# One transformer block with routed experts: the third weight matrix's split moved one unit on the vector and scalar engines, the second expert's gather moved before a stage boundary

## Chip, cores and metric

The kernel runs on one core of a Trainium2 chip. The metric is the device time of one execution in microseconds (us); lower is better. The core has five engines that run their own instruction streams and wait for one another through semaphores: PE (TensorE, matrix products), DVE (VectorE), ACT (ScalarE), POOL (GpSimd, which also issues the indirect DMAs here) and SP (SyncE, which issues the plain DMAs).

## What is computed

The reference adds two sub-layers to `x` (2 x 2048 x 512, float32). The first is causal self-attention, cross-attention to a 128-row context and a dense layer, each with a layer norm. The second, with which the change deals, is a mixture of 32 experts over the 4096 tokens, plus one shared expert:

```
w, idx = _gate(xf, wg)                       # 4 of 32 experts per token
...
keep = pos < cap                             # cap = 640 rows per expert
...
xe = xp[buf_tok].reshape(E, cap, DIM)        # gather the rows of each expert
h = silu(einsum('ecd,edh->ech', xe, w1)) * einsum('ecd,edh->ech', xe, w3)
out = einsum('ech,ehd->ecd', h, w2) * buf_w.reshape(E, cap, 1)
y = zeros.at[buf_tok].add(out)               # scatter back
z = silu(xf @ sw1) * (xf @ sw3) @ sw2        # shared expert
return y + z
```

## The kernel before

The program is three blocks of engine programs, one after the other: preparation (`prepare`), attention with routing and the shared expert (`attend_and_tokens`), and the 32 experts (`experts`). At the end of a block every engine meets the others before any goes on; in the profile that shows as a wait for the sequencer at line 137 or 619.

**Precision.** Every expert product is made from two parts of each operand: a rounded `hi` and the rest `lo`, with three matmuls in place of one (lines 61 to 63). So each weight matrix that arrives from memory in `w_raw` is split: ACT copies it to `hi` (`split_hi`, line 305, 128 x 2048) and DVE subtracts to get `lo` (`split_lo`, line 309). Line 305 waits until the matrix has landed (`raw_loaded`), line 309 until `hi` is there (`raw_hi`), and SP's next load of that matrix (line 300) waits for the finished split (`raw_split`). Matrices 0 and 1 are w1 and w3, matrix 2 is w2.

**One expert** has up to 640 row slots in five tiles. A table made by the routing tells how full an expert is; each engine branches to code for a width of 640, 512 or 384 rows (`by_width`). The work of an expert goes in *units* (`units_of`). For 384 and 512 there are four units n = 0 to 3, one for each chunk of 128 hidden columns; for 640 each chunk is halved to 320 columns, so there are eight. `per_turn` is the number of units per chunk, 1 or 2.

PE, for each unit: where a chunk begins, it first *turns* one chunk of the **next** expert's rows, five 128 x 128 transposes (line 1370) into the PSUM banks `TURN` and the next; then it makes 24 matmuls for h (w1 and w3). After the last unit come the output matmuls with w2, 12 per tile. There is one pair of banks for a turned chunk, so before turn c PE waits until DVE is through with chunk c - 1 (`xT_split`).

ACT, for each unit: where a chunk begins, copy the turned chunk to `xeT_hi` (line 1440); `silu` of the finished unit (line 1446); copy the gate to `ge_hi` (line 1448). In the unit n = `per_turn` it then splits w2's hi part. After the last unit it makes the hi parts of the next expert's w1 and w3.

DVE, for each unit: `xeT_lo` of the turned chunk (line 1475), which frees the banks; `gate_e` (line 1480); `ge_lo` (line 1487). In the unit n = `per_turn` it then makes w2's lo part. After the last unit it multiplies and adds the output tiles into `yo` (line 1499), with the lo parts of the next w1 and w3 between.

POOL, for each expert e: gathers the present output rows into `yo` (line 1351), gathers the rows of expert e + 2 into `xe` (line 314) once expert e + 1's rows are all turned, and scatters the finished tiles (line 1360). Each is five indirect DMAs.

**At the boundary.** The rows of expert 0 are gathered at the end of `attend_and_tokens`, those of expert 1 by the first instruction of POOL in `experts`. PE first turns expert 0's four chunks into eight banks, ACT and DVE make `xeT_hi` and `xeT_lo` of each (lines 1428 and 1460), and PE's first unit waits for these and for expert 1's gathered rows. The second row buffer shares memory with the shared expert's first weight, which is free when all 32 hidden chunks of the shared expert are made (`sh_made`).

Of the kernel before, what the change touches and what calls it, by code (L numbers as in the profile page):

```python
# [15 lines left out]
B, S, D = 2, 2048, 512  # L16
C = D // P
# [3 lines left out]
G = S // GN  # L21
# [569 lines left out]
def attend_and_tokens(nc, k, ahead, norm_x, shared, shared_weights, x, W1, gamma, beta, b1, x1_dram, xn_dram, xnT_dram,  # L591
# [27 lines left out]
    with ExitStack() as ctx:  # L619
# [108 lines left out]
        @block.gpsimd  # L728
        def _(pool):
            pool.memset(zero[:], 0.0).then_inc(s["zeros_made"], 1)  # L730

            pool.iota(spare[:, :, 0], [[1, ST]], base=N, channel_multiplier=ST).then_inc(s["zeros_made"], 1)
            pool.memset(spare[:, :, 1], 0).then_inc(s["zeros_made"], 1)

            pool.memset(m["prefix"][:], 1.0).then_inc(s["tri_zero"], 1)
            pool.memset(m["ones"][:], 1.0).then_inc(s["tri_made"], 1)
            pool.memset(m["run"][:], 0.0).then_inc(s["tri_made"], 1)
            for i in range(E // 2):
                pool.memset(m["bit"][:, 2 * i:2 * i + 2], float(2 ** i)).then_inc(s["bits_made"], 1)

            pool.iota(spare_i[:], [[P * TOPK, GT], [1, TOPK]], base=E * CAP,
                      channel_multiplier=TOPK).then_inc(s["iotas_made"], 1)
            pool.iota(token_i[:], [[P, GT], [0, TOPK]], base=0, channel_multiplier=1).then_inc(s["iotas_made"], 1)

            in_tok = Tally(s["eps_added"])
            pool.wait_ge(s["tri_zero"], 1)

            pool.affine_select(out=m["prefix"][:], in_=m["prefix"][:], compare_op=ALU.is_gt, fill=0.0, base=0,
                               pattern=[[1, P]], channel_multiplier=-1).then_inc(s["tri_made"], 1)
            pool.wait_ge(s["zeros_made"], 3)  # L750
            for t in range(ST):
                pool.dma_start(xn_dram[N + t * P:N + (t + 1) * P, :], zero[:]).then_inc(s["spare_stored"], 16)
            for e in range(E):
                pool.dma_start(table[e * CAP:(e + 1) * CAP, :].rearrange("(p t) w -> p (t w)", p=P),
                               spare[:].rearrange("p t w -> p (t w)")).then_inc(s["spare_stored"], 16)
            for step, tokens in plan:
                if step in x_stats_at:
                    norm_x.rstd(pool, x_stats_at[step], k["neg_half"])
                for name, g in tokens:
                    if name.startswith("stats"):  # L760
                        n = int(name[5]) - 1
                        pool.wait_ge(s["var_ready"], 4 * g + n + 1)
                        ln_rstd(pool, m["rstd"][:], m["veps"][:], k["neg_half"][:], m["mv"],
                                EPS_X if n == 3 else EPS_H, in_tok, s["rstd_ready"])
                    if name.startswith("scatter"):
                        if name == "scatter0":
                            pool.wait_ge(s["slots_ready"], g + 1)
                            if g == 0:
                                pool.wait_ge(s["spare_stored"], 16 * (ST + E))
                        each = GT * TOPK // SCATTER_STEPS  # L770
                        for i in range(int(name[7:]) * each, (int(name[7:]) + 1) * each):
                            t, j = divmod(i, TOPK)
                            pool.indirect_dma_start(  # L773
                                out=table, out_offset=bass.IndirectOffsetOnAxis(ap=slot[:, t, j:j + 1], axis=0),
                                in_=pair[:, t, j, :], in_offset=None).then_inc(s["scattered"], 16)

            pool.wait_ge(ahead.s["slots_loaded"], 16)
            ahead.gather(pool, 0)

        @block.tensor  # L780
        def _(pe):
# [489 lines left out]
def experts(nc, k, ahead, shared, tiles, out):  # L1271
# [6 lines left out]
    with ExitStack() as ctx:  # L1278
# [61 lines left out]

        @block.gpsimd
        def _(pool):
            ahead.gather(pool, 1)
            pool.wait_ge(shared.s["y_stored"], 16 * B * G)
            pool.memset(yo[:], 0.0).then_inc(s["yo_zeroed"], 1)
            pool.wait_ge(s["yo_zeroed"], 1)
            for e in range(E):
                if e:
                    pool.wait_ge(s["scattered"], 16 * ST * e)
                for t in range(ST):  # L1350
                    pool.indirect_dma_start(  # L1351
                        out=yo[:, t, :], out_offset=None, in_=out,
                        in_offset=bass.IndirectOffsetOnAxis(ap=slots[:, e, t, 0:1], axis=0),
                        bounds_check=N - 1, oob_is_err=False).then_inc(s["y_gathered"], 16)
                if e + 2 <= E:
                    pool.wait_ge(s["turned"], C * (e + 2))
                    ahead.gather(pool, e + 2)
                for t in range(ST):
                    pool.wait_ge(s["o_ready"], ST * (e + 1) + t + 1)
                    pool.indirect_dma_start(  # L1360
                        out=out, out_offset=bass.IndirectOffsetOnAxis(ap=slots[:, e, t, 0:1], axis=0),
                        in_=yo[:, t, :], in_offset=None, bounds_check=N - 1, oob_is_err=False
                        ).then_inc(s["scattered"], 16)
            pool.wait_ge(s["scattered"], 16 * ST * E)
# [59 lines left out]
        @block.scalar  # L1424
        def _(act):
            for c in range(C):
                act.wait_ge(s["turned"], c + 1)
                act.copy(xT[0][:, 0, c, :], ps[:, 2 * c:2 * c + 2, :].rearrange("p k n -> p (k n)")[:, 0:CAP]
                         ).then_inc(s["xT_hi"], 1)

            def expert(e, width):
                units = units_of(width)
                by, per_turn = 2 * C // len(units), len(units) // C
                following = bass.ds((e + 1) & 1, 1)
                for n, (hc, cut) in enumerate(units):
                    w = cut.stop - cut.start
                    if n % per_turn == 0:
                        c = n // per_turn
                        act.wait_ge(s["turned"], e * C + C + c + 1)
                        act.copy(xT[0][:, following, c, :].rearrange("p a n -> p (a n)"),  # L1440
                                 ps[:, TURN:TURN + 2, :].rearrange("p k n -> p (k n)")[:, 0:CAP]
                                 ).then_inc(s["xT_hi"], 1)
                    act.wait_ge(s["h_made"], e * (2 * C) + by * (n + 1))
                    if n >= 2:
                        act.wait_ge(s["gated"], e * (2 * C) + by * (n - 1))
                    act.activation(sil[:, n % 2, 0:w], ps[:, 2 * (n % 3), 0:w], ACT.Silu).then_inc(s["silu_made"], by)  # L1446
                    act.wait_ge(s["gated"], e * (2 * C) + by * (n + 1))
                    act.copy(gs[0][:, hc, cut], gate[:, n % 2, 0:w]).then_inc(s["gate_hi"], by)
                    if n == per_turn:
                        ahead.split_hi(act, e, 2)  # L1450
                for m in range(2):
                    ahead.split_hi(act, e + 1, m)

            each_expert(act, expert)

        @block.vector
        def _(dve):
# [8 lines left out]
            def expert(e, width):  # L1466
# [3 lines left out]
                for n, (hc, cut) in enumerate(units):  # L1470
                    w = cut.stop - cut.start
                    if n % per_turn == 0:
                        c = n // per_turn
                        dve.wait_ge(s["xT_hi"], e * C + C + c + 1)
                        dve.tensor_tensor(xT[1][:, following, c, :].rearrange("p a n -> p (a n)"),  # L1475
                                          ps[:, TURN:TURN + 2, :].rearrange("p k n -> p (k n)")[:, 0:CAP],
                                          xT[0][:, following, c, :].bitcast(F32).rearrange("p a n -> p (a n)"),
                                          ALU.subtract).then_inc(s["xT_split"], 1)
                    dve.wait_ge(s["silu_made"], e * (2 * C) + by * (n + 1))  # L1479
                    dve.tensor_tensor(gate[:, n % 2, 0:w], ps[:, 2 * (n % 3) + 1, 0:w], sil[:, n % 2, 0:w], ALU.mult  # L1480
                                      ).then_inc(s["gated"], by)
                    if n == 0:
# [3 lines left out]
                    dve.wait_ge(s["gate_hi"], e * (2 * C) + by * (n + 1))  # L1486
                    dve.tensor_tensor(gs[1][:, hc, cut], gate[:, n % 2, 0:w], gs[0][:, hc, cut].bitcast(F32),
                                      ALU.subtract).then_inc(s["g_split"], by)
                    if n == per_turn:
                        ahead.split_lo(dve, e, 2)  # L1490
                dve.wait_ge(s["weight_ready"], e + 1)
                dve.wait_ge(s["y_gathered"], e * (16 * ST) + 16 * ST)
                made = 0
# [32 lines left out]
```

## Time and profile before

| | |
|---|---|
| runs, median of 3 | 2640.49 us (2638.37 to 2641.35) |
| the profiled execution, its own time | 2639.6 us |
| its span, first to last instruction | 2637.9 us |
| busy: PE / DVE / ACT / POOL | 95% / 48% / 27% / 30% of the span |
| mean granted TensorE clock | 0.981 of full speed |
| experts stage | 1384 us to the end |

The busy shares are means over three very different stages. A group of rows names a line, an engine, an operation and the tiles it writes and reads; "idle before" is the time for which the engine stood still just ahead of such instructions, and the name behind the arrow is what ended it. PE's own idle rows tell what its wait was for.

### The profile page before, as it was taken

How to read it: one execution, taken by the hardware profiler on the slowest of the kernel's cores; microseconds unless marked ns; L12 is line 12 of the kernel's file. 1: busy time of each engine (PE TensorE's matmuls, PEld its weight loads, DVE VectorE, ACT ScalarE, POOL GpSimd, SP SyncE). 2: the span in 40 equal slices, each digit the busy share in tenths (PEclk: the TensorE clock that was granted, in tenths of full speed). 3: DMA queues.
4: the chain of work that ended last, by engine and by line, in shares of the span. 5: the costliest groups of instructions: out<-in, count | busy, mean ns of one | idle time of the engine just before them, and what ended most of it. 6: DMA issues, size and time to landing. Idle time of an engine off the chain costs nothing. (4 is left out here: it accounts for less than half of the span.)

```text
span 2637.9 us, 31192 instructions
## 1 busy us (share of the span) xinstructions
PE 2512.6 (95%) x11384; PEld 1866.1 (71%) x11384; DVE 1267.0 (48%) x2321; ACT 715.1 (27%) x1089; POOL 782.6 (30%) x766
## 2 busy tenths in 40 slices
PE   7999999999899998999988999999999999999997
PEld 5454545455454544778777779888999898998986
DVE  2144544463635444564543445554544554545454
ACT  0121212122121212223222333333433333323332
POOL 1200111212030301102033454364544545344343
PEclk9999999999999999999998999999999999999999
DMA  4101001010101011132445455465555556455452
GB/s 166 38 17 64 17 32 48 17 64 17 64 17 64 17 64 64 64 111 82 144 134 161 148 186 172 142 191 164 172 170 159 180 159 187 143 165 173 152 182 94
DMA packets 133929, 290.49 MB, mean 110 GB/s; under 512 B 25062, under 2 KB 25062, under 8 KB 131808
## 3 DMA queue, kind: packets, MB, share of 16 engines
q1 hardware_dynamic: 89536, 181.91, 21.4%
q0 software_dynamic: 44320, 107.64, 13.0%
q8 instruction: 42, 0.69, 0.1%
q14 instruction: 31, 0.25, 0.0%
HBM read 233.54 MB, written 77.10 MB: 118 GB/s over the span
## 5 line engine op out<-in xcount | busy, mean ns | idle before, releaser
L61 PE MATMUL ps_exp<-xeT_hi,ew_hi 128*128 x1472 | 502.4, 341 | 0.0
L63 PE MATMUL ps_exp<-xeT_hi,ew_lo 128*128 x1472 | 491.0, 334 | 0.0
L62 PE MATMUL ps_exp<-xeT_lo,ew_hi 128*128 x1472 | 490.7, 333 | 0.0
L1360 POOL DMA_INDIRECT out<-yo,slots x160 | 219.7, 1373 | 291.7 <-DVE yo L1499 257.0
L63 PEld LDWEIGHTS ps_exp<-xeT_hi,ew_lo 128*128 128x128 f32 x1472 | 279.0, 190 | 13.2
L62 PEld LDWEIGHTS ps_exp<-xeT_lo,ew_hi 128*128 128x128 f32 x1472 | 280.0, 190 | 11.6
L61 PEld LDWEIGHTS ps_exp<-xeT_hi,ew_hi 128*128 128x128 f32 x1472 | 279.8, 190 | 11.4
L267 POOL TENSOR_SCALAR veps<-mv 128x4 f32<-128x4 f32 x32 | 15.1, 471 | 863.3 <-DVE mv L280 863.3
L1480 DVE TENSOR_TENSOR gate_e<-ps_exp,sil_e 128x320 f32<-128x320 f32 (+2 forms) x184 | 100.3, 545 | 337.2 <-ACT sil_e L1446 337.2
L309 DVE TENSOR_TENSOR ew_lo<-w_raw,ew_hi 128x2048 fp32r<-128x2048 f32 x98 | 224.3, 2289 | 78.0 <-ACT ew_hi L305 78.0
L848 PE MATMUL ps_att<-V,probsT 128*128 128x512 f32 x544 | 254.0, 610 | 4.5 <-ACT probsT L939 4.1
L829 PE MATMUL ps_att<-xnT,QM 128*128 128x512 f32 (+3 forms) x640 | 244.4, 531 | 0.0
L314 POOL DMA_INDIRECT xe<-xn,slots x165 | 159.0, 964 | 274.3 <-PE ps_exp L1370 221.8
L1351 POOL DMA_INDIRECT yo<-out,slots x160 | 180.6, 1129 | 137.3 <-DMA out<-yo,slots 96.2
L63 PE MATMUL ps_exp<-ew_hi,ge_lo 128*128 128x512 f32 x536 | 209.0, 390 | 0.0
L62 PE MATMUL ps_exp<-ew_lo,ge_hi 128*128 128x512 f32 x536 | 208.8, 390 | 0.0
L61 PE MATMUL ps_exp<-ew_hi,ge_hi 128*128 128x512 f32 x536 | 208.6, 389 | 0.0
L1446 ACT ACTIVATE sil_e<-ps_exp 128x320 f32<-128x320 f32 (+2 forms) x184 | 88.7, 482 | 415.4 <-PE ps_exp L63 351.9
L829 PEld LDWEIGHTS ps_att<-xnT,QM 128*128 128x128 f32 x640 | 115.3, 191 | 108.6 <-issue 101.0
L305 ACT CAST ew_hi<-w_raw 128x2048 fp32r<-128x2048 f32 x98 | 183.6, 1906 | 0.0
L848 PEld LDWEIGHTS ps_att<-V,probsT 128*128 128x128 f32 x544 | 100.9, 196 | 110.2 <-issue 104.9
L773 POOL DMA_INDIRECT slot_table<-pair,slot x128 | 132.5, 1035 | 121.5 <-DVE slot L1230 82.2
(192 smaller groups left out, 3642.0 us busy)
## 6 DMA issues: line engine op xcount, KB each, us to landing
w_raw<-in_L_ffn_w SPq DMA_DIRECT2D x98, 1024.0 KB, 5.3
XN<-in_x SPq DMA_DIRECT2D x8, 1024.0 KB, 5.3
T<-in_x SPq DMA_DIRECT2D x8, 1024.0 KB, 5.2
x<-A SPq DMA_DIRECT2D x8, 1024.0 KB, 4.2
xn<-H SPq DMA_DIRECT2D x8, 1024.0 KB, 4.3
xn2T<-T SPq DMA_DIRECT2D x8, 1024.0 KB, 4.3
xT<-xn2T SPq DMA_DIRECT2D x8, 1024.0 KB, 10.3
x1t<-x SPq DMA_DIRECT2D x8, 1024.0 KB, 6.3
```

The source lines that it names most:

```text
L61: pe.matmul(out, lhsT[0], rhs[0], start=start, stop=False)
L62: pe.matmul(out, lhsT[0], rhs[1], start=False, stop=False)
L63: return pe.matmul(out, lhsT[1], rhs[0], start=False, stop=stop)
L305: act.copy(self.W[m][0][:], self.raw[m][:]).then_inc(self.raw_hi[m], 1)
L309: dve.tensor_tensor(self.W[m][1][:], self.raw[m][:], self.W[m][0][:].bitcast(F32), ALU.subtract).then_inc(self.raw_split[m], 1)
L314: pool.indirect_dma_start(out=self.xe[min(e, 1)][:, t, :], out_offset=None, in_=self.xn_dram, in_offset=bass.IndirectOffsetOnAxis(ap=self. ...
L773: pool.indirect_dma_start(out=table, out_offset=bass.IndirectOffsetOnAxis(ap=slot[:, t, j:j + 1], axis=0), in_=pair[:, t, j, :], in_offset ...
L829: mm = pe.matmul(ps[:, bank, 0:w], QM[:, c, a % GT * P:(a % GT + 1) * P], xnT[:, c, 512 * j:512 * j + w], start=(c == 0), stop=(c == C - 1))
L848: mm = pe.matmul(ps[:, O, :], probsT[:, i % 2, (t % 4) * P:(t % 4 + 1) * P], V[:, t, :], start=(t == 0), stop=(t == a % QT))
L1351: pool.indirect_dma_start(out=yo[:, t, :], out_offset=None, in_=out, in_offset=bass.IndirectOffsetOnAxis(ap=slots[:, e, t, 0:1], axis=0), ...
L1360: pool.indirect_dma_start(out=out, out_offset=bass.IndirectOffsetOnAxis(ap=slots[:, e, t, 0:1], axis=0), in_=yo[:, t, :], in_offset=None, ...
L1480: dve.tensor_tensor(gate[:, n % 2, 0:w], ps[:, 2 * (n % 3) + 1, 0:w], sil[:, n % 2, 0:w], ALU.mult).then_inc(s["gated"], by)
```

## The change

Two edits, three lines of code each.

In the experts, ACT's copy of w2's hi part goes from the end of unit n = `per_turn` to a place ahead of that unit's silu, right behind the copy of the turned chunk. DVE's subtraction for w2's lo part goes from the end of unit n = `per_turn` to unit n = 2 x `per_turn`, right behind that unit's `xeT_lo` and ahead of its gate.

At the boundary, POOL gathers expert 1's rows at the end of `attend_and_tokens`, behind those of expert 0 and a wait for `sh_made`, and no longer at the start of `experts`.

```diff
             pool.wait_ge(ahead.s["slots_loaded"], 16)
             ahead.gather(pool, 0)
+            pool.wait_ge(shared.s["sh_made"], B * G * C)
+            ahead.gather(pool, 1)
...
         def _(pool):
-            ahead.gather(pool, 1)
             pool.wait_ge(shared.s["y_stored"], 16 * B * G)
...
                                  ).then_inc(s["xT_hi"], 1)
+                    if n == per_turn:
+                        ahead.split_hi(act, e, 2)
                     act.wait_ge(s["h_made"], e * (2 * C) + by * (n + 1))
...
                     act.copy(gs[0][:, hc, cut], gate[:, n % 2, 0:w]).then_inc(s["gate_hi"], by)
-                    if n == per_turn:
-                        ahead.split_hi(act, e, 2)
...
                                           ALU.subtract).then_inc(s["xT_split"], 1)
+                    if n == 2 * per_turn:
+                        ahead.split_lo(dve, e, 2)
                     dve.wait_ge(s["silu_made"], e * (2 * C) + by * (n + 1))
...
                                       ALU.subtract).then_inc(s["g_split"], by)
-                    if n == per_turn:
-                        ahead.split_lo(dve, e, 2)
```

How the instructions stand on DVE in the code for 384 rows, from the gate of unit 1 to the gate of unit 2, before (`REGISTER_ALU` and `ISA` rows only work out addresses or wait):

```order
L1480 TENSOR_TENSOR gate_e<-ps_exp,sil_e 128x384 [waits silu_made_x]
L1487 TENSOR_TENSOR ge_lo<-gate_e,ge_hi 128x384 [waits gate_hi_x]
L309 TENSOR_TENSOR ew_lo<-w_raw_88,ew_hi 128x2048 [waits raw_hi2]
L1475 ISA [waits xT_hi_x]
L1475 TENSOR_TENSOR xeT_lo<-ps_exp,xeT_hi 128x640
L1480 TENSOR_TENSOR gate_e<-ps_exp,sil_e 128x384 [waits silu_made_x]
```

and with the change (the lines stand three further down):

```order
L1483 TENSOR_TENSOR gate_e<-ps_exp,sil_e 128x384 [waits silu_made_x]
L1490 TENSOR_TENSOR ge_lo<-gate_e,ge_hi 128x384 [waits gate_hi_x]
L1476 ISA [waits xT_hi_x]
L1476 TENSOR_TENSOR xeT_lo<-ps_exp,xeT_hi 128x640
L309 TENSOR_TENSOR ew_lo<-w_raw_88,ew_hi 128x2048 [waits raw_hi2]
L1483 TENSOR_TENSOR gate_e<-ps_exp,sil_e 128x384 [waits silu_made_x]
```

The 128 x 2048 subtraction and the 128 x 640 one have changed places; the rows for 512 are the same with 512 in place of 384. On ACT, in the code for 384 rows, unit 1 and the first instructions of unit 2, before:

```order
L1440 COPY xeT_hi<-ps_exp 128x640
L1443 REGISTER_ALU
L1446 ACTIVATE sil_e<-ps_exp 128x384 [waits h_made_x]
L1448 CAST ge_hi<-gate_e 128x384 [waits gated_x]
L304 ISA
L305 CAST ew_hi<-w_raw_88 128x2048 [waits raw_loaded2]
L1439 REGISTER_ALU
L1440 ISA [waits turned_x]
```

and with the change:

```order
L1441 COPY xeT_hi<-ps_exp 128x640
L304 ISA
L305 CAST ew_hi<-w_raw_88 128x2048 [waits raw_loaded2]
L1446 REGISTER_ALU
L1449 ACTIVATE sil_e<-ps_exp 128x384 [waits h_made_x]
L1451 CAST ge_hi<-gate_e 128x384 [waits gated_x]
L1440 REGISTER_ALU
L1441 ISA [waits turned_x]
```

The 128 x 2048 copy now stands ahead of the silu, and nothing of it stands between the gate's copy and the next turned chunk. On POOL at the boundary (`xe_89` and `xe_90` are the two row buffers), before:

```order
L314 DMA xe_89<-xn,slots 128x512 x4
L619 UNCONDITIONAL_BRANCH
L1341 UNCONDITIONAL_BRANCH [waits barrier_Pool_Activation_PE_DVE_SP_gather]
L314 DMA xe_90<-xn,slots 128x512 x5
L1345 MEMSET yo 128x2560 [waits y_stored_s]
```

and with the change:

```order
L314 DMA xe_89<-xn,slots 128x512 x4
L314 DMA xe_90<-xn,slots 128x512 [waits sh_made_s]
L314 DMA xe_90<-xn,slots 128x512 x4
L619 UNCONDITIONAL_BRANCH
L1343 UNCONDITIONAL_BRANCH [waits barrier_Pool_Activation_PE_DVE_SP_gather]
L1346 MEMSET yo 128x2560 [waits y_stored_s]
```

The five gathers of expert 1 have gone from behind the meeting of the engines to ahead of it.

## Rows read from the trace of the kernel before

**Rows 1.** The page, part 1: busy us and share, instructions of each engine.
```profile
PE 2512.6 (95%) x11384; PEld 1866.1 (71%) x11384; DVE 1267.0 (48%) x2321; ACT 715.1 (27%) x1089; POOL 782.6 (30%) x766
```
**Rows 2.** Who waited for whom, PE, 1384 to 2638: total us, times, longest.
```profile
PE ps_exp L1370 <- DVE xeT_lo L1475: 28.1, 18, 2.0
```
**Rows 3.** Line 1446 by itself: durations in ns, then its shapes with their counts.
```profile
L1446 ACT ACTIVATE sil_e<-ps_exp x184: 437/438/600, 1403.1 to 2615.9; 128x320 f32<-128x320 f32 x112, 128x512 f32<-128x512 f32 x40, 128x384 f32<-128x384 f32 x32
```
**Rows 4.** Windows, one expert each: us; busy PE, PEld, DVE, ACT, POOL; clock, DMA.
```profile
1716.97:1746.31 29.34, 27.30 (x153) 25.42 (x152) 15.07 (x19) 11.92 (x15) 16.05 (x16) 1.00 0.56 172
1746.31:1777.25 30.94, 28.90 (x153) 27.02 (x152) 16.34 (x20) 12.02 (x15) 18.24 (x16) 0.94 0.61 182
...
2395.24:2426.19 30.95, 28.91 (x154) 27.02 (x153) 15.07 (x19) 12.02 (x15) 16.27 (x16) 0.94 0.54 168
1483.40:1519.80 36.40, 35.21 (x165) 28.96 (x164) 18.16 (x20) 12.79 (x15) 16.67 (x16) 1.00 0.54 177
1592.64:1636.61 43.97, 43.97 (x273) 41.53 (x272) 21.43 (x29) 15.08 (x23) 19.30 (x19) 1.00 0.56 169
```
**Rows 5.** Timeline of PE: turns 2 and 3 of a 384 expert: start, us.
```profile
1726.40 0.27 PE L1370 MATMUL ps_exp<-ident,xe 128*128 128x128 f32 x1
1733.34 0.33 PE L1370 MATMUL ps_exp<-ident,xe 128*128 128x128 f32 x1 [2.04 <-DVE xeT_lo L1475]
```
**Rows 6.** Timeline of ACT, the same expert.
```profile
1723.61 0.69 ACT L1440 CAST xeT_hi<-ps_exp 128x640 f32 x1
1726.66 0.49 ACT L1446 ACTIVATE sil_e<-ps_exp 128x384 f32<-128x384 f32 x1 [2.36 <-PE ps_exp L63]
...
1728.32 1.91 ACT L305 CAST ew_hi<-w_raw 128x2048 fp32r<-128x2048 f32 x1
```
**Rows 7.** Timeline of DVE, the same expert.
```profile
1724.46 0.82 DVE L1475 TENSOR_TENSOR xeT_lo<-ps_exp,xeT_hi 128x640 f32 x1
...
1730.26 2.29 DVE L309 TENSOR_TENSOR ew_lo<-w_raw,ew_hi 128x2048 fp32r<-128x2048 f32 x1 [1.19 <-ACT ew_hi L305]
1732.47 0.82 DVE L1475 TENSOR_TENSOR xeT_lo<-ps_exp,xeT_hi 128x640 f32 x1
```
**Rows 8.** Timeline of PE, turns 2 and 3 of a 512 expert.
```profile
1495.47 0.38 PE L1370 MATMUL ps_exp<-ident,xe 128*128 128x128 f32 x2
1502.85 0.33 PE L1370 MATMUL ps_exp<-ident,xe 128*128 128x128 f32 x1 [1.19 <-DVE xeT_lo L1475]
```
**Rows 9.** Timeline of PE, the first turns of the experts and the first unit.
```profile
1384.42 3.97 PE L1370 MATMUL ps_exp<-ident,xe 128*128 128x128 f32 x20 [9.02 <-PEq L619]
1396.56 1.32 PE L1370 MATMUL ps_exp<-ident,xe 128*128 128x128 f32 x5 [8.16 <-DMA xe<-xn,slots]
```
**Rows 10.** Timeline of POOL, the last gather of expert 0, the first of expert 1.
```profile
1377.82 0.95 POOL L314 DMA_INDIRECT xe<-xn,slots  x1 [0.30 <-issue]
1385.02 0.94 POOL L314 DMA_INDIRECT xe<-xn,slots  x1 [6.26 <-POOLq L619]
```
**Rows 11.** Timeline of DVE, the last two chunks of expert 0.
```profile
1388.61 1.56 DVE L1460 TENSOR_TENSOR xeT_lo<-ps_exp,xeT_hi 128x640 fp32r<-128x640 f32 x2 [0.23 <-ACT xeT_hi L1428]
```
**Rows 12.** The chain that ended last, about 1390: the last gather until it landed.
```profile
1390.01 6.33 DMA xe<-xn,slots
```
**Rows 13.** DMA issues, 1716 to 1780: count, KB each, median us to landing.
```profile
w_raw<-in_L_ffn_w SPq DMA_DIRECT2D x7, 1024.0 KB, 5.3
...
xe<-xn,slots POOLq DMA_INDIRECT x10, 3.7
```
**Rows 14.** Windows, the first two chunks of expert 0.
```profile
1396.56:1406.55 9.99, 9.99 (x55) 9.99 (x56) 1.89 (x4) 1.59 (x3) 2.99 (x3) 0.76 0.41 115
1406.55:1414.13 7.58, 7.58 (x55) 7.58 (x54) 2.97 (x6) 4.20 (x6) 0.00 (x0) 1.00 0.00 0
```
**Rows 15.** Timeline of POOL, gathers of a 384 expert and of the one behind it.
```profile
1730.72 2.70 POOL L1351 DMA_INDIRECT yo<-out,slots  x1 [0.30 <-issue]
...
1769.43 0.94 POOL L314 DMA_INDIRECT xe<-xn,slots  x1 [0.30 <-issue]
```

## Prediction

> **What bounds the kernel now.** I went from the whole to the place. The page's first part says that PE works for 2512.6 us, 95% of the span [rows 1]: a change can only win back what PE stands still, or works at half clock. The list of PE's waits over the experts stage [rows 2] has one large entry: the turns (line 1370) waited 18 times, 28.1 us in all, for DVE's `xeT_lo`. Which experts are these? The shapes of the silu [rows 3] count them: 112 pieces of 320 columns at eight to an expert are 14 experts of 640, 40 of 512 columns at four are 10, 32 of 384 are 8. Ten and eight are the 18 waits. The windows by expert agree [rows 4]: an expert of 640 takes 43.97 us and PE is busy for all of them; one of 512 takes 36.40 with 35.21 busy; one of 384 takes 29.34 with 27.30 busy, or, four times out of the eight, 30.94 to 30.96, with the clock at 0.94 on average.
>
> Where in the expert? Turns 0 and 2 of a 384 expert stand at 1716.97 (its window's start) and 1726.40 [rows 4, 5], so 4.71 us lie between turns that nothing holds up. Turn 3 comes 6.94 us later, at 1733.34: **2.23 us** late. In a 512 expert turn 2 is 12.07 us behind the start (1483.40 to 1495.47), 6.03 each, and turn 3 is 7.38 behind it, so **1.35** late [rows 4, 8]. The cause is a chain on two engines [rows 6, 7]: ACT makes w2's hi part at 1728.32, for 1.91 us, ahead of copying turned chunk 2; DVE makes the lo part at 1730.26, for 2.29 us, and only then `xeT_lo` of chunk 2, 1732.47 to 1733.29. Turn 3 follows 0.05 us later.
>
> **The split, step by step.** No instruction is added or taken away; in each expert one of ACT and one of DVE is moved.
>
> *ACT's hi part, now ahead of silu 1.* ACT is through with chunk 1 at 1723.61 + 0.69 = 1724.30 and stands idle until silu 1 at 1726.66, 2.36 us [rows 6]. The copy takes 1.91 and fits with 0.45 to spare. So silu 1 and what is queued behind it (the gate's copy, then chunk 2) are not late; cost 0. It now asks for w2 earlier in the expert, which is a rival below.
>
> *DVE's lo part, now behind `xeT_lo` 2.* With both splits out of the way, chunk 2 goes as chunk 1 does: turn 1 at about 1721.69, its `xeT_lo` ended 1724.46 + 0.82 = 1725.28 [rows 7], 3.59 us later. Turn 2 at 1726.40 makes that 1729.99; turn 3 is due 4.71 us after turn 2, at 1731.11. So the wait goes, with 1.1 us to spare, more in the 512 experts, whose units are longer.
>
> *What stands behind the moved lo part:* the gate of unit 2. The split then runs from about 1729.99 to 1732.28. The silu follows its turn by 0.26 us (1726.40, 1726.66) and takes 0.49 [rows 5, 6], so silu 2 ends at about 1731.9 and the gate is some 0.4 late. ACT's copy of that gate and chunk 3 shift as much; PE asks for them only behind unit 3, 4.7 us later. Cost 0; without that cover it would be 0.4 x 18 = 7 us. In a 640 expert the split lies ahead of the gate of piece 4, which PE needs two pieces later; two pieces with a turn take 7.58 us [rows 14] against 2.29. Cost 0.
>
> So the stalls give 8 x 2.23 + 10 x 1.35 = **31.3 us**; the idle time booked by the waits, 28.1 [rows 2], is the lower bound.
>
> *The clock.* Four of the eight 384 experts take 1.6 us more (30.94 against 29.34) at a granted clock of 0.94 instead of 1.00 [rows 4], that is, a stretch at 1.2 GHz in place of 2.4. All 640 and later 512 experts, with idle times of 1.2 us or none, have 1.00. I take these stretches to be the stall's consequence, and 4 x 1.6 = **6.4 us** to go with it.
>
> **The gather.** It does not simply go. PE's first unit now starts at 1396.56, after 8.16 us of waiting for expert 1's rows [rows 9], whose five gathers POOL could begin only behind the meeting, at 1385.02 [rows 10]; the last is issued at 1390.01 and lands 6.33 later [rows 12]. The new wait for `sh_made` costs nothing: PE's last product of the shared expert ended 9.02 us ahead of 1384.42, at 1375.4 [rows 9], before POOL's last gather of expert 0. The five keep a pace of (1390.01 - 1385.02) / 4 = 1.25 us, 6.2 in all. Ahead of the meeting they lengthen POOL's part of the stage, and POOL comes last: its own last gather ended at 1378.77, and the others, PE included, go on with it some 5.5 us later [rows 9, 10]. If that 5.5 is a fixed tail, the first turns move from 1384.42 to 1390.66. The first unit also needs the four chunks of expert 0, whose last `xeT_lo` ends at 1390.17, 5.75 us behind the first turn [rows 9, 11]; it would start at 1396.4, as late as now. One wait takes the place of the other: gain 0.1, I take **0**. Bounds: if the meeting did not hang on POOL, the chunks and the gather would both be ready at about 1390.4, a gain of 6.1; if the tail grows by a gather's step, a loss of 1.3.
>
> The first chunk of expert 0 took 9.99 us at a clock of 0.76, the second 7.58 at 1.00 [rows 14]: 2.4 us lost behind those 8.16 of idling. With the change PE idles there only for 1396.4 - 1390.66 - 3.97 = 1.8 us. Idle times of 1.2 never cost the clock, those of 2.0 did in half the cases, so I take **1.4** of the 2.4; bounds 0 and 2.4.
>
> **Sum:** 31.3 + 6.4 + 0 + 1.4 = 39.1 us from the profiled execution's 2639.6, which leaves 2600.5. The median of the runs lies 0.9 above that execution, so I forecast 2601.
>
> **Rivals.**
>
> *The clock stretches stay* (they come of something else): 2601 + 6.4 = 2607. For it: the same stall lowered the clock only in half the cases. Against: no expert without the 2.0 us stall shows one, save the first of width 512 right behind the first expert. 7%.
>
> *The boundary is cheaper than a fixed tail.* If POOL's tail is in truth a wait until its gathers have landed, and these land 3.7 us after issue as among the experts [rows 13] rather than 6.33, the meeting ends at 1384.06 + 3.7 = 1387.8 and not 1390.5: 2.7 better, 2598. For it: 1377.82 + 6.33 is 1384.15, just when the engines went on. 12%. The Trainium skill, DMA: Bandwidth & Descriptors, on the anatomy of one DMA on the GpSimd path, gives 2.0 us plus one ns for each 436 bytes, an estimated 2.6 us for a gather of 256 KB, under both rows; by it the gain would be 3.8.
>
> *The gathers become the bound in 384 experts.* There an expert will take 27.1 us. POOL's gather stood for 2.70 us where its neighbours take 0.94 to 0.95, while DVE's split ran [rows 7, 10, 15]. In the expert at 1716.97 POOL is free at 1733.42, so five gathers issue until 1738.7 and the last lands by 1742.1 at 3.7 us, against 1744.1, when PE wants it: 2 us of slack. In the next one (1746.31) the last is issued at 1769.43 and lands at 1773.1, against 1773.4: nothing to spare. At 6.33 us the first kind loses 0.6, the second 2.3. Five 384 experts follow a 384 or 512 one; 4 x 0.6 + 2.3 = 4.7 us, and a further 1.7 each if one more gather is held up, 13 in all: 2606 to 2614. 7%. The Trainium skill, SBUF — State Buffer, on the two separate sides, says why: in some of its modes DVE holds a port pair that GpSimd needs to write descriptors, which blocks it for the whole operation. That rule speaks against putting a DVE split beside POOL's gathers; rows 15 agree with it.
>
> *The wait only changes place* (DVE's 2.29 us come back at the gate of unit 2): then the turns' 31 us are paid behind unit 3, and only the start's 1.4 remains, 2639. Against: the 4.7 us of cover. 3%.
>
> *Slower:* ACT now meets w2's landing in unit 1 with silu 1 behind it. Were w2 late, silu, gate and chunk 2 would be late with it, in up to 31 experts. SP loads w2 when its split is done, in the changed 384 expert at 1732.3; the next expert begins at 1744.1, its turn 1 at 1748.8, and ACT asks for w2 2.6 us behind that (1724.30 less 1721.69), 19 us after the load's issue. Behind wider experts it is longer. The load takes 5.3 us [rows 13]. Seven experts follow one of 384; to end 0.2% above 2640 all 39 us and another 5 must go, 44 / 7 = 6.3 us in each: a load of some 25 us, five times the row's, gives 2646. 2%.
>
> **How the numbers follow.** The forecast has 69% and its own range is 2597 to 2605 (28.1 for 31.3 on one side, 2.4 for 1.4 and a better meeting on the other). Adding the clock's case and the near half of the gathers' gives 2596 to 2609. A measurement of this kernel tells about 0.2%, 5 us, from no change. Faster by more: all but the last two cases, 0.95; within: 0.03; slower: 0.02.
>
> **What would show it.** Right: PE's waits for `xeT_lo` gone from the list, 384 experts at 27.1 us, 512 at 35.1, 640 still 43.97, all at clock 1.00; the first turns some 6 us later than 1384.4, and the first unit within 1.5 us of 1396.5, with no wait for the gather. Wrong: any wait of the turns above 0.5 us, whether for DVE or for `xe`; a 640 expert longer than 44; a wait of ACT for w2; or first turns still at 1384.

## The result, and the profile after

The changed kernel takes **2596.82 us**, the median of 6 runs (2594.7 to 2601.04), where the kernel before takes 2639.43 (median of 6, 2636.36 to 2643.4): a ratio of 0.984, with a 95% interval of 0.9829 to 0.985. That is 42.6 us faster. The forecast was 2601 and its range 2596 to 2609. The profiled execution of the changed kernel took 2600.27 us by its own time, with a span of 2598.6; the one before took 2639.6. So the trace accounts for 39.3 us, where the sum had 39.1.

The page, part 1, of the changed kernel answers to [rows 1]: the same instructions, with PE busy 9 us less (fewer products at half clock) in a span that is 39 us shorter.
```profile
PE 2503.6 (96%) x11384; PEld 1862.0 (72%) x11384; DVE 1266.3 (49%) x2321; ACT 714.9 (28%) x1089; POOL 775.1 (30%) x766
```
PE's waits from 1370 to 2600 (total us, times, longest) answer to [rows 2]:
```profile
PE ps_exp L1371 <- PEq L619: 13.8, 1, 13.8
PE ps_exp L1371 <- issue: 2.5, 1, 2.5
PE ps_exp L1371 <- DVE xeT_lo L1461: 1.6, 1, 1.6
```
The 18 waits for `xeT_lo` inside the experts (28.1 us) are gone. What is left stands once: the meeting of the engines ahead of the experts, a stop of PE between experts 0 and 1 that nothing in the profile ends ("issue"), which was there before too, and a new, short wait ahead of the first unit.

Windows of the changed kernel, columns as in [rows 4]: the first two chunks of expert 0, then one expert of 512, one of 640 and two of 384.
```profile
1394.88:1412.83 17.95, 17.95 (x107) 17.94 (x107) 4.68 (x9) 5.78 (x9) 2.52 (x3) 0.83 0.28 97
1480.98:1516.03 35.05, 35.05 (x165) 29.04 (x164) 18.19 (x20) 12.78 (x15) 17.09 (x16) 1.00 0.55 184
1586.14:1630.11 43.97, 43.97 (x274) 41.53 (x273) 21.33 (x29) 15.07 (x23) 19.33 (x19) 1.00 0.57 168
1709.12:1736.24 27.12, 27.12 (x153) 25.52 (x152) 15.10 (x19) 11.93 (x15) 15.63 (x16) 1.00 0.59 189
1736.24:1763.34 27.10, 27.10 (x154) 25.50 (x152) 16.39 (x20) 11.92 (x15) 17.89 (x16) 1.00 0.66 206
```
An expert of 384 takes 27.1 us where it took 29.34 or 30.95, one of 512 35.05 for 36.40, one of 640 is unchanged. In each the busy time of PE equals the window, and the clock is 1.00. Only expert 1, of 512, still has a stretch at half clock (36.70 us), right behind that stop.

PE's timeline (start, us) at the start of the stage, and turns 1, 2 and 3 of the 384 expert that starts at 1709.12, now evenly 4.7 us apart:
```profile
1388.74 4.50 PE L1371 MATMUL ps_exp<-ident,xe 128*128 128x128 f32 x20 [13.76 <-PEq L619]
1394.88 0.69 PE L1371 MATMUL ps_exp<-ident,xe 128*128 128x128 f32 x2 [1.64 <-DVE xeT_lo L1461]
...
1713.84 0.27 PE L1371 MATMUL ps_exp<-ident,xe 128*128 128x128 f32 x1
1718.58 0.38 PE L1371 MATMUL ps_exp<-ident,xe 128*128 128x128 f32 x2
1723.30 0.27 PE L1371 MATMUL ps_exp<-ident,xe 128*128 128x128 f32 x1
```
ACT's timeline there: the split now stands between chunk 1 and silu 1.
```profile
1715.76 0.69 ACT L1441 CAST xeT_hi<-ps_exp 128x640 f32 x1
1716.34 1.91 ACT L305 CAST ew_hi<-w_raw 128x2048 fp32r<-128x2048 f32 x1
1718.84 0.49 ACT L1449 ACTIVATE sil_e<-ps_exp 128x384 f32<-128x384 f32 x1 [0.59 <-PE ps_exp L63]
```
And DVE's: chunk 2's `xeT_lo` first, w2's lo part behind it, then the gate.
```profile
1721.34 0.82 DVE L1476 TENSOR_TENSOR xeT_lo<-ps_exp,xeT_hi 128x640 f32 x1
1722.08 2.28 DVE L309 TENSOR_TENSOR ew_lo<-w_raw,ew_hi 128x2048 fp32r<-128x2048 f32 x1
1724.28 0.55 DVE L1483 TENSOR_TENSOR gate_e<-ps_exp,sil_e 128x384 f32<-128x384 f32 x1
```
ACT still waits 0.59 us for silu 1, so its moved copy costs nothing. Chunk 2 is ready at 1722.16, 1.14 us ahead of turn 3; the forecast gave it 1.1. The gate starts at 1724.28, behind the split instead of behind its silu: late by a few tenths, as forecast, and nobody waits for it.

POOL's timeline answers to [rows 10, 15]: expert 0's last gather, expert 1's last, the first work behind the meeting, then gathers among the experts.
```profile
1377.40 0.95 POOL L314 DMA_INDIRECT xe<-xn,slots  x1 [0.30 <-issue]
1383.65 0.95 POOL L314 DMA_INDIRECT xe<-xn,slots  x1 [0.30 <-issue]
1388.70 2.23 POOL L1346 MEMSET yo<- 128x2560 f32 x1 [4.11 <-POOLq L619]
...
1722.98 2.26 POOL L1352 DMA_INDIRECT yo<-out,slots  x1 [0.30 <-issue]
...
1758.97 0.95 POOL L314 DMA_INDIRECT xe<-xn,slots  x1 [0.30 <-issue]
```
The gathers of expert 1 now stand ahead of the meeting, the last at 1383.65. A gather beside DVE's split is still held, 2.26 us for 0.95, but no expert starts late for it.

**Where the 39.3 us come from,** as differences between the two profiled executions:

| stretch | before | after | gain | forecast |
|---|---|---|---|---|
| up to the shared expert's last product | 1375.02 | 1374.60 | 0.42 | not touched |
| from that product's start to the first unit | 21.54 | 20.28 | 1.26 | 0 |
| first unit to expert 1 | 48.76 | 49.39 | -0.63 | 1.4 |
| expert 1 to the end | 1192.53 | 1154.28 | 38.25 | 31.3 + 6.4 |

Two rows differ from the forecast, both at the start of the stage, and in opposite ways. The median of 6 lies another 3.45 us under this execution; the shared expert's end, ahead of every changed line, came between 1370.2 and 1378.7 in the executions profiled for this study, so a few microseconds are scatter.

### The profile page after: what moved, and what is told of

It reads as the page before. It is cut to its first block and busy times, and to the rows that moved or that the text cites. A ratio compares the mean times of both kernels' runs of the same rounds, so it can differ in the third digit from the quotient of the medians.

```text
span 2598.6 us, 31192 instructions
## 1 busy us (share of the span) xinstructions
PE 2503.6 (96%) x11384; PEld 1862.0 (72%) x11384; DVE 1266.3 (49%) x2321; ACT 714.9 (28%) x1089; POOL 775.1 (30%) x766
## 5 line engine op out<-in xcount | busy, mean ns | idle before, releaser
L1352 POOL DMA_INDIRECT yo<-out,slots x160 | 172.2, 1076 | 137.6 <-DMA out<-yo,slots 97.8
```

The costliest lines, as they stand in the source:

```text
L1352: pool.indirect_dma_start(out=yo[:, t, :], out_offset=None, in_=out, in_offset=bass.IndirectOffsetOnAxis(ap=slots[:, e, t, 0:1], axis=0), ...
```

## The experiments

Three questions are open. Is the gain all the split's, and which half of it matters? Did the clock fall because of the stall? And what does the meeting wait for at the start of the stage: is there a fixed tail, as the prediction had it, or the landing of POOL's gathers, its rival? The kernel before, run on the same chips, had medians of 2637.8 to 2639.2. Diffs are against the changed kernel unless something else is said.

### The split alone

```diff
@@ POOL, end of the stage before
-            pool.wait_ge(shared.s["sh_made"], B * G * C)
-            ahead.gather(pool, 1)
@@ POOL, head of the experts
+            ahead.gather(pool, 1)
```


> The two moved splits alone, the second gather back behind the meeting. My theory: the splits carry nearly the whole gain and the gather 1 to 3 us of it, so 2598 to 2600 us, no wait of the turns for xeT_lo in the list, experts of 384 at 27.1 and of 512 at 35.05 us, first turns at 1384 and first unit at 1396 as before. Rival (the boundary carries a good part): 2605 us or more.

Measured: 2600.01 us (2599.09 to 2601.82), ratio 0.9855, interval 0.9839 to 0.9872. PE's waits:
```profile
PE ps_exp L1370 <- PEq L619: 9.1, 1, 9.1
PE ps_exp L1370 <- DMA xe<-xn,slots: 8.3, 1, 8.3
PE ps_exp L1370 <- issue: 2.6, 1, 2.6
```
The split takes all waits for `xeT_lo` away; the start is that of before. The first unit comes 21.71 us behind the start of the shared expert's last product (before 21.54), and the wait of 8.3 us for expert 1's rows is back.

### The gather alone

The same edit the other way round, on the kernel before:
```diff
@@ POOL, end of the stage before
+            pool.wait_ge(shared.s["sh_made"], B * G * C)
+            ahead.gather(pool, 1)
@@ POOL, head of the experts
-            ahead.gather(pool, 1)
```


> The moved gather alone, both splits where they were. My theory: 1 to 3 us faster than before, 2636 to 2638 us; 18 waits for xeT_lo of 28 us stay, and in about half of the 384 experts the clock falls; first turns at 1388.7, first unit at 1394.9. Rival (the boundary carries a good part): 2630 us or less.

Measured: 2636.43 us (2632.99 to 2639.49), ratio 0.9992, interval 0.9982 to 1.0001: not told from no change, though the expected 1 to 3 us fit. PE's wait is that of [rows 2] to the tenth:
```profile
PE ps_exp L1371 <- DVE xeT_lo L1476: 28.1, 18, 2.0
```
The first unit comes 20.16 us behind the start of the shared expert's last product, 1.4 earlier than before. Four of the eight 384 experts show the lower clock again, not quite the same four. So the gather has no part in the 38 us that the experts gained.

### One half of the split each

DVE's half alone (ACT's copy is put back behind the gate's):
```diff
@@ ACT
-                    if n == per_turn:
-                        ahead.split_hi(act, e, 2)
                     act.wait_ge(s["h_made"], e * (2 * C) + by * (n + 1))
...
                     act.copy(gs[0][:, hc, cut], gate[:, n % 2, 0:w]).then_inc(s["gate_hi"], by)
+                    if n == per_turn:
+                        ahead.split_hi(act, e, 2)
```


> DVE's lo part moved, ACT's hi part left behind the gate's copy of its unit; the gather moved as in the change. My theory: ACT's 1.9 us still stand ahead of turned chunk 2, whose xeT_lo then ends at about 5.4 us behind its turn, against 4.7 between turns in a 384 expert and 6.0 in a 512 one: turn 3 is 0.7 us late in the eight 384 experts and on time in the 512 ones, 5 to 6 us over the change, 2602 to 2603 us. Rival 1 (ACT's place does not matter): 2597. Rival 2 (ACT's place is the cause): 18 waits stay, 2625 or more.

ACT's half alone (DVE's lo part is put back at the end of unit 1):
```diff
@@ DVE
-                    if n == 2 * per_turn:
-                        ahead.split_lo(dve, e, 2)
...
                                       ALU.subtract).then_inc(s["g_split"], by)
+                    if n == per_turn:
+                        ahead.split_lo(dve, e, 2)
```


> ACT's hi part moved, DVE's lo part left at the end of its unit, ahead of xeT_lo of chunk 2; the gather moved as in the change. My theory: the lo part starts 1.2 us earlier than before, when ge_lo ends, and xeT_lo of chunk 2 ends 5.7 us behind its turn in a 384 expert (turn 3 1.0 late) and 6.4 in a 512 one (0.3 to 0.4 late): 8 x 1.0 + 10 x 0.35 = 11.5 us over the change, 2608 us, and no fall of the clock in any expert, since no wait reaches 2 us. Rival (DVE's place does not matter once hi is early): 2597.

DVE's half alone measured 2607.2 us (2606.36 to 2608.53), ratio 0.9882 (0.9866 to 0.9899). PE's wait in it:
```profile
PE ps_exp L1371 <- DVE xeT_lo L1476: 4.3, 8, 0.5
```
and the window of a 384 expert:
```profile
1707.64:1735.74 28.10, 27.56 (x154) 25.43 (x153) 15.27 (x19) 11.93 (x15) 15.82 (x16) 1.00 0.57 182
```
ACT's half alone measured 2608.91 us (2604.18 to 2609.51), ratio 0.9881 (0.9865 to 0.9898). PE's wait in it:
```profile
PE ps_exp L1371 <- DVE xeT_lo L1476: 6.1, 8, 0.8
```
and the window of a 384 expert:
```profile
1709.76:1737.86 28.10, 27.34 (x154) 25.46 (x152) 15.04 (x19) 11.91 (x15) 16.12 (x16) 1.00 0.57 179
```
Each half takes most of the stall; with either alone the eight 384 experts take 28.10 us, 0.98 too many, 8 x 0.98 = 7.8 us in all, and those of 512 are on time or 0.1 late. The expectation for DVE's half was too low. Turn 3 is 0.70 late as it said, but the output products at the expert's end start later too, so an expert loses more than its turn does. In both kernels no 384 expert shows a lower clock: a stop of 0.5 to 0.8 us did not cost it.

### The suspected wait doubled

To see how the clock depends on the stall, the kernel before, with DVE making the lo part of w2 twice, once into a tile that nobody reads:
```diff
                     if n == per_turn:
+                        dve.wait_ge(ahead.raw_hi[2], e + 1)
+                        dve.tensor_tensor(spare_lo[:], ahead.raw[2][:], W[2][0][:].bitcast(F32), ALU.subtract)
                         ahead.split_lo(dve, e, 2)
```


> The kernel before, with DVE's lo part of w2 made twice in a row (once into a tile that nobody reads), so that the suspected cost is doubled. Theory: each of the 18 late turns is 2.2 us later (4.4 in an expert of 384, 3.55 in one of 512), experts of 640 stay at 43.97, and since the waits are now above 3 us the clock falls in all 18 and costs about 1.6 us in each: 2639 + 18 x 2.2 + 14 x 1.6 = 2701 us. Rival 1 (the falls of the clock are not the wait's doing): 2639 + 40 = 2679. Rival 2 (turn 3 is held by something else): 2639.

Measured: 2708.43 us, ratio 1.0262 (1.0241 to 1.0282). PE's wait:
```profile
PE ps_exp L1371 <- DVE xeT_lo L1476: 67.9, 18, 4.3
```
Windows of two 512 experts, a 640 and two 384 ones:
```profile
1490.84:1529.46 38.62, 35.23 (x166) 28.96 (x164) 20.35 (x21) 12.79 (x15) 17.14 (x16) 1.00 0.51 166
1529.46:1569.68 40.22, 36.84 (x165) 30.10 (x164) 20.35 (x21) 12.78 (x15) 17.04 (x16) 0.96 0.50 156
1608.31:1652.27 43.96, 43.96 (x273) 41.53 (x272) 23.45 (x30) 14.94 (x23) 19.33 (x19) 1.00 0.56 169
1770.36:1804.36 34.00, 29.74 (x153) 27.86 (x152) 18.51 (x21) 12.02 (x15) 19.13 (x16) 0.90 0.55 166
1888.25:1921.42 33.17, 28.91 (x153) 27.02 (x152) 17.24 (x20) 12.02 (x15) 16.25 (x16) 0.95 0.52 152
```
The wait grows by 67.9 - 28.1 = 39.8 us, 18 times 2.2, the length of the doubled instruction: in all 18 the turn hangs on the chain that the prediction read. The stop is now 3.4 us in a 512 and 4.3 in a 384 expert, and 16 of the 18 lose clock (before, four of the eight 384 ones; expert 1 too, behind its own stop), 1.6 us in some (40.22 - 38.62), from 1.3 up to 2.8 in others. So the expected 2701 was 7 too low: it gave every fall 1.6 us. Nor did all 18 fall, as it had for waits above 3 us; two of the 512 experts kept their clock behind 3.4 us, and no row here shows a length of stop from which it always falls. The 640 experts, which do not wait, lose nothing with the doubled work in them. So the lower clock follows the stall.

### Both gathers behind the meeting

```diff
@@ POOL, end of the stage before
-            pool.wait_ge(ahead.s["slots_loaded"], 16)
-            ahead.gather(pool, 0)
-            pool.wait_ge(shared.s["sh_made"], B * G * C)
-            ahead.gather(pool, 1)
@@ POOL, head of the experts
+            pool.wait_ge(ahead.s["slots_loaded"], 16)
+            ahead.gather(pool, 0)
+            ahead.gather(pool, 1)
@@ PE
-            pe.wait_ge(gathered, 16 * ST)
+            pe.wait_ge(s["gathered_first"], 16 * ST)
```
(The first gather has a semaphore of its own, and PE's wait for `gathered` in each expert counts one gather less; both left out here.)

> Both first gathers stand behind the meeting of the engines (with a semaphore of its own for the first); the rest is the change. Theory A (POOL's part of the meeting lasts until its gathers have landed, or some 4 to 5 us after the last): the meeting no longer hangs on them and comes at about 1377.5, when SP and DVE are through; the ten gathers are issued from 1378 to 1390.5, the first turns start at about 1387, the first unit at 1393 to 1395, when the second gather has landed: 0 to 2 us faster than the change, 2595 to 2597. Theory B (the meeting is late for another reason): it stays at 1384 or later, the gathers follow it, and the first unit comes 6 us or more later than in the change: 2603 or more.

Measured: 2596.15 us (2592.66 to 2597.97), ratio 0.984 (0.9824 to 0.9857). POOL's first and last gather behind the meeting:
```profile
1375.38 0.99 POOL L314 DMA_INDIRECT xe<-xn,slots  x1 [11.83 <-POOLq L619]
...
1386.69 0.95 POOL L314 DMA_INDIRECT xe<-xn,slots  x1 [0.30 <-issue]
```
Its DMA issues from 1368 to 1392, the gathers' row (count, median us to landing):
```profile
xe<-xn,slots POOLq DMA_INDIRECT x10, 7.1
```
PE's first turns and first unit:
```profile
1387.66 4.30 PE L1370 MATMUL ps_exp<-ident,xe 128*128 128x128 f32 x20 [15.14 <-DMA xe<-xn,slots]
1393.60 0.66 PE L1370 MATMUL ps_exp<-ident,xe 128*128 128x128 f32 x4 [1.64 <-DVE xeT_lo L1460]
```
With no gather ahead of it the meeting is over by 1375.38. PE's last product ended 15.14 us ahead of 1387.66, at 1372.5, so that is 2.9 us at most; before it was 9.0 [rows 9], in the changed kernel 13.8. So the meeting has no tail of 5.5 us: it waits for what POOL has in flight. Nothing is won by that here, since expert 0's rows must land all the same, and beside the weight loads that start with the stage they take 7.1 us: the first unit is 21.47 us behind the start of the shared expert's last product.

### The landing waited for

```diff
             ahead.gather(pool, 1)
+            pool.wait_ge(ahead.s["gathered"], 32 * ST)
```


> The change, with one wait added for POOL ahead of the meeting: until both gathers have landed. Theory A (the meeting waits for the landing anyhow): the meeting at 1388.6 as in the change, time the same within 1 us. Theory B (POOL needs a fixed 4 to 5 us behind its last indirect DMA, as at the end of the program): landing at about 1387.3, then the tail: the meeting at 1392 or later, 3 to 4 us slower than the change.

Measured: 2595.74 us (2595.11 to 2596.78), ratio 0.9841 (0.9824 to 0.9857). POOL:
```profile
1381.66 0.95 POOL L314 DMA_INDIRECT xe<-xn,slots  x1 [0.30 <-issue]
1387.74 2.23 POOL L1347 MEMSET yo<- 128x2560 f32 x1 [5.13 <-POOLq L619]
```
From the last gather to the work behind the meeting 6.08 us pass, against 5.05 (1383.65 to 1388.70) in the changed kernel. An explicit wait for the landing adds 1.0 us; had there been a tail apart from the landing, the two would have been added, 3 to 4 us more. The traces before and after say the same directly. Here is the landing of the last gather ahead of the meeting alone, before (issued at 1377.82) and after (at 1383.65):
```profile
DMA to landing us min/median/max: 5.4/5.4/5.4
DMA to landing us min/median/max: 3.7/3.7/3.7
```
They landed at 1383.2 and 1387.4, and PE's first turns stand 1.2 and 1.4 us behind. Together with the last experiment this settles the landing.

### PE kept busy up to the meeting, and the gap filled

PE stands still for 13.8 us ahead of the first turns. In one kernel it makes 54 products of 512 columns first, into a bank that is overwritten; in another it makes four of them in the gap ahead of the first unit; a third has both:
```diff
@@ PE, end of the stage before
+            for i in range(54):
+                pe.matmul(ps[:, 0, :], shared.gs[0][:, 0, 0:P], shared.W[2][0][:, 0, :], start=True, stop=True)
@@ PE, behind the four first turns
+            pe.wait_ge(s["xT_split"], 1)
+            for i in range(4):
+                pe.matmul(ps[:, 0, :], W[0][0][:, 0, 0:P], W[0][0][:, 0, :], start=True, stop=True)
```


> The change, with 54 products of 512 columns added at the end of PE's part before the meeting, whose result nobody reads; they should last 12 us, from 1375 to 1387. Theory (PE's 14 us of standing still cost the clock for the first turns and the first chunk): the clock stays at 2.4 GHz over the meeting, the 20 turns take 2 to 3 us instead of 4.1, the first unit starts 1 us earlier and its first chunk takes 7.6 us instead of about 10: 3 to 4 us faster than the change, 2593 to 2594. Rival (the first chunk is slow for its DMAs or for code that is fetched): no faster, 2597.

> The change, with four products of 512 columns, whose result nobody reads, between PE's 20 first turns and its first unit. Theory (the idling there costs the clock): the wait for xeT_lo at 1393 shrinks below 0.5 us, the clock comes back at most 4 us behind the first turn and stays, expert 0 takes 52.7 to 53.0 us as in the looks in which the clock came back by itself, and the time is at the lower end of the change's runs, 2594 to 2596. Rival (the clock at the start has nothing to do with that gap): expert 0 at 55.5 as in the first profile of the change in half the looks, 2597 or 2598.

> The change with both kinds of extra products whose result nobody reads: 54 ahead of the meeting and four between the first turns and the first unit. Theory (the clock never falls at the boundary): first unit 18.7 us behind the last product of the shared expert instead of 20.3, first two chunks in 15.2 us in every look, which is 1.6 us faster than the change at its best and 4.3 faster than at its worst. If the one-off stop of PE's sequencer comes a second time, between experts 1 and 2, as in the run with the 54 alone, 2.6 to 4 us of that are lost again and nothing is left: same as the change within its scatter.

Measured: PE kept busy 2598.34 us (2597.89 to 2600.16), ratio 0.9851 (0.9834 to 0.9867); the gap filled 2597.51 (2594.76 to 2601.29), ratio 0.9846 (0.983 to 0.9863); both 2596.61 (2594.48 to 2599.94), ratio 0.9841 (0.9827 to 0.9854). The first two chunks of expert 0, PE kept busy:
```profile
1392.82:1409.60 16.78, 16.78 (x107) 16.77 (x108) 4.68 (x9) 5.78 (x9) 3.80 (x4) 0.90 0.39 141
```
the gap filled:
```profile
1392.13:1407.36 15.23, 15.23 (x107) 15.21 (x107) 4.68 (x9) 5.78 (x9) 2.52 (x3) 1.00 0.33 116
```
both:
```profile
1397.24:1412.47 15.23, 15.22 (x107) 15.22 (x107) 4.67 (x9) 5.79 (x9) 3.78 (x4) 1.00 0.42 151
```
Keeping PE busy brings the first turns down to 2.37 us from 4.50 and the first unit 1.6 us nearer, but the gap ahead of it stays, 2.2 us, and the clock falls there; and PE now stops twice, ahead of expert 1 and of expert 2:
```profile
1440.03 0.76 PE L1373 MATMUL ps_exp<-ident,xe 128*128 128x128 f32 x5 [1.50 <-DVE yo L1502]
1477.72 0.76 PE L1373 MATMUL ps_exp<-ident,xe 128*128 128x128 f32 x5 [2.43 <-issue]
```
The profile puts the first stop down to DVE's `yo`, but PE's wait there asks only for the first two tiles of expert 0, and these were made 6.7 us earlier, so nothing in the profile explains either. From expert 1 to the end this kernel takes 1156.9 us, 2.6 more than the change: what was won at the start was paid back there. The expected 2593 to 2594 was missed. With the gap filled the two chunks took 15.23 us at full clock in both profiled executions. That is not shown to be the filling's doing: the start of the change does the same in some executions (below), and the median missed the expected 2594 to 2596. The kernel with both is 3.2 us under the third measurement of the change, on the same chip, with intervals that overlap: under what this measurement tells from no change, so no version here is shown to beat the change.

### The change again

> The change itself once more, on the chip of the two below. Theory (the 2 us of idling between the 20 first turns and the first unit cost the clock in some executions and not in others): 2595 to 2601 us, and the first two chunks of expert 0 take either 17.5 us with the clock below 1.00 or 15.2 us at 1.00; the experts from the third on the same to 0.05 us in either case.

> The change a third time, as the measure for the run below: 2595 to 2600 us; first two chunks of expert 0 in 15.2 or in 17.9 us.

Measured: 2598.08 us (2597.04 to 2599.29), ratio 0.9845 (0.9828 to 0.9861), and 2599.79 (2598.75 to 2601.39), ratio 0.9856 (0.9841 to 0.9872). Over three measurements the change gains 42.6, 41.1 and 38.0 us. In the profiled execution of the first the start has its full clock, in that of the second (17.97 us) it does not:
```profile
1394.75:1409.97 15.22, 15.22 (x107) 15.21 (x107) 4.68 (x9) 5.78 (x9) 2.52 (x3) 1.00 0.32 113
```

## Why the prediction was right, and where it was not

**The stalls: right.** 8 x 2.23 + 10 x 1.35 = 31.3 us was the term. The 384 experts fell by 2.2 us and the 512 ones by 1.35 to 1.4, some 31.5. The doubled lo part showed that every one of the 18 waits hangs on this chain, and the split alone kept the gain.

**The clock stretches: right.** No expert behind expert 1 has one, in the change and in either half, and doubling the stall gave them to 16 of 18 experts. That 6.4 us would go with the stall is thereby shown; the rival of the staying clock (2607) falls.

**The cover of the moved steps: right.** ACT's idle time before silu 1 covered the hi part, the gate's few tenths were hidden, the 640 experts stayed at 43.97, and no wait of ACT for w2 or of PE for a gather shows inside the experts. So the rivals "the wait only changes place" (2639), "the gathers become the bound" (2606 to 2614) and the slower one (2646) fall. The Trainium skill, SBUF — State Buffer, on the two separate sides, ties the blocked writing of descriptors, which the prediction named, to DVE's two-port modes; of a DVE operation with two inputs in SBUF and a GpSimd operation that reads SBUF it says that the first to start keeps the other out for its whole length. The rows of both kernels agree with the second: a gather, which reads its row numbers from `slots`, took 2.70 us before and 2.26 after beside DVE's split, which has two such inputs, and ended 0.9 us behind the split each time.

**The gather: the step that failed.** The prediction read the 5.5 us behind POOL's last gather as a fixed tail, put the first turns at 1390.66 and set the gain to 0. It is no tail but the landing, which the second rival had (12%). The ten gathers landed after 3.5 to 5.9 us in the changed kernel, by the rows of their tile, so the five more cost 4.7 us at the meeting (9.0 to 13.8 of waiting), not 6.2, and the first unit came 1.3 earlier. The last of the ten landed after 3.7 us, where the last of the five had taken 5.4. That is the rival's 3.7; it had a gain of 2.7 because it left out the 1.4 us from the landing to the first turns, and that these take 4.50 us at half clock and not 3.97. By the letter of the prediction's signs, the wait of 1.64 us ahead of the first unit speaks against it, though its own sum has 1.8 there. The Trainium skill, DMA: Bandwidth & Descriptors, on the anatomy of one DMA, gave an estimated 2.6 us; no gather of an expert's rows (`xe`) landed in less than 3.2 us in the trace before or after.

**The clock at the start: mis-sized, and for another reason.** The term was 1.4 us of the 2.4 lost behind 8.16 us of idling [rows 14]. To the next turn the two chunks took 17.3 to 17.4 us in three profiled executions with that long wait. With the short one, 1.64 us by the row of PE above, they took 15.2 in three, a gain of 2.2, and 17.9 to 18.0 in five, a loss of 0.5, the profiled execution of the change among them. What the prediction took for a middle value is one of two outcomes, and the mean over the eight is about +0.5. Nor was it the short wait that cost the clock, as the prediction and the expectations had it. These are windows of the changed kernel, columns as in [rows 4]: the wait for the meeting, the first turns, the short wait and the first 6 us behind it; and last, of the change measured again (15.22 us), the short wait:
```profile
1377.10:1388.74 11.64, 0.00 (x0) 0.03 (x1) 0.00 (x0) 0.00 (x0) 5.70 (x7) 0.50 0.75 264
1388.74:1393.24 4.50, 4.50 (x20) 4.10 (x20) 1.95 (x3) 2.08 (x3) 3.35 (x3) 0.50 0.70 228
1393.24:1394.88 1.64, 0.00 (x1) 0.00 (x0) 1.35 (x2) 0.69 (x1) 1.33 (x2) 0.50 1.04 401
1394.88:1400.80 5.92, 5.92 (x23) 5.92 (x24) 0.82 (x1) 0.69 (x1) 2.52 (x3) 0.50 0.84 294
1393.11:1394.75 1.64, 0.00 (x1) 0.01 (x1) 1.34 (x2) 0.69 (x1) 1.33 (x2) 0.78 1.05 405
```
In the first the clock, at 1.00 still from 1375.00 to 1376.90, is at its lower level (0.50, 1.2 GHz) for the rest of the wait for the meeting, and comes back only 6 us into the first unit. In the second it comes back during the short wait and stays. So the clock was lost in the 13.8 us of standing still ahead of the first turns, and what differs is whether it is back when the first unit begins. What decides that stays open.

**The sum** came out at 39.3 for 39.1 because the gather's 1.3 us and the clock's 2 us less than forecast nearly cancelled, beside 0.4 of scatter and 0.6 more than forecast from expert 1 on: it rests on the 31.3 and the 6.4, and is no proof of the two small terms.

## What to carry to other kernels

Put work that nobody awaits soon behind the instruction that others wait for, in a stretch where its engine stands idle, and do it on every engine of the chain: each half of this move alone left about 1 us in every 384 expert. A stall is priced with the clock that it costs, in rows that have one: here a stall of 2 us cost 1.6 more in half the narrow experts, and one of 3.4 to 4.3 nearly everywhere. POOL's indirect DMAs moved ahead of a meeting of all engines are not hidden; here the meeting lasted until they had landed.

## What had not been expected of the hardware

The meeting at the end of this stage waits for POOL's own DMAs: at most 2.9 us behind PE's last product with none in flight, 9.0 with five gathers, 13.8 with ten.

The clock answered to short stops in no steady way. None fell behind 0.5 to 0.8 us inside a 384 expert or 1.2 in a 512 one, 4 of 8 behind 2.0 us, 16 of 18 behind 3.4 to 4.3, and the price of one was 1.3 to 2.8 us. Behind the long stop at the meeting it was back by the first unit in three executions of eight.

PE stops once between experts 0 and 1, for 2.4 us before and 2.5 after, though nothing in the profile holds it; with 54 more products in its program it stopped there for 1.5 and between experts 1 and 2 for 2.4. In the changed kernel the DMA rows of 1438 to 1442 have 0.02 MB on queue 8, of the kind `instruction`, and that queue moves nothing from 1482 to the end. Whether the stop waits for such a transfer was not tried.
